# Attention scores in four PSUM banks with one exponential for two of them, and row-maximum products in two banks

**Trace summary.** One profiled execution on the slowest core, in us unless ns is written; L12 is line 12 of the kernel. 1 busy time (PEld: TensorE's weight loads), 2 busy tenths in 40 slices (PEclk: granted clock), 3 DMA queues, 4 the chain that ended last, 5 costly groups with the idle time before them and its releaser, 6 DMA issues. The chain is left out here.

```text
span 979.7 us, 13251 instructions; the slowest of 8 cores (976.4 to 979.7 us)
## 1 busy us (share of the span) xinstructions
PE 953.7 (97%) x4894; PEld 701.9 (72%) x4894; DVE 618.8 (63%) x929; ACT 431.9 (44%) x1006; POOL 300.9 (31%) x225
## 2 busy tenths in 40 slices
PE   5999999999999999999999999999999999999997
PEld 3777888887778888888888888878788544444343
DVE  4889988877854533234242444349899767666795
ACT  3864545445744312221221123154522566666675
POOL 1212232122101222022011201322420599999402
PEclk9999999999999999999999999999999999999999
DMA  8573342224253301111010132497597207010201
GB/s 272 159 196 132 123 150 77 81 71 143 92 156 115 111 26 51 33 43 44 22 43 22 61 91 64 129 138 189 125 193 166 62 1 162 2 43 1 55 1 43
DMA packets 49038, 90.31 MB, mean 92 GB/s; under 512 B 5403, under 2 KB 6151, under 8 KB 48776
## 3 DMA queue, kind: packets, MB, share of 16 engines
q1 hardware_dynamic: 46858, 85.36, 32.5%
q10 hardware_dynamic: 2116, 4.11, 2.1%
HBM read 58.38 MB, written 15.80 MB: 76 GB/s over the span
## 5 line engine op out<-in xcount | busy, mean ns | idle before, releaser
L1422 DVE TENSOR_REDUCE all_mx<-psum 128x1 f32<-128x512 f32 x256 | 160.7, 682 | 50.3 <-PE psum L1403 50.0
L1896 ACT ACTIVATE l_prob<-psum 128x512 f32<-128x512 f32 x256 | 131.6, 614 | 58.6 <-PE psum L1962 58.2
L1229 DVE CAST ff_gh<-ff_g 128x512 fp32r<-128x512 f32 x64 | 30.4, 476 | 187.8 <-ACT ff_g L1193 185.2
L1193 ACT ACTIVATE ff_g<-psum,l_cols 128x512 f32<-128x512 f32 x64 | 44.2, 690 | 235.1 <-PE psum L74 235.0
L1875 POOL TENSOR_TENSOR l_acc<-l_acc,l_prob 128x2048 f32<-128x2048 f32 x27 | 124.6, 4617 | 8.7 <-ACT l_prob L1896 5.6
L72 PE MATMUL psum<-l_rows_hi,l_w_lo 128*128 128x512 f32 x208 | 82.5, 397 | 1.1 <-DVE l_rows_lo L584 1.1
L74 PE MATMUL psum<-l_rows_hi,l_w_hi 128*128 128x512 f32 x208 | 81.3, 391 | 0.0
L73 PE MATMUL psum<-l_rows_lo,l_w_hi 128*128 128x512 f32 x208 | 81.3, 391 | 0.0
L72 PE MATMUL psum<-ff_w_hi,ff_gl 128*128 128x512 f32 x192 | 75.7, 394 | 0.3 <-DVE ff_w_lo L150 0.3
L1962 PE MATMUL psum<-all_qst,all_kst 98*128 98x512 f32 x192 | 74.8, 432 | 0.8 <-ACT l_prob L1896 0.8
L1403 PE MATMUL psum<-all_kst,all_qst 96*128 96x512 f32 x192 | 73.8, 403 | 1.5 <-DVE all_mx L1422 1.3
(11 more groups left out here) (281 smaller groups left out, 2148.3 us busy)
## 6 DMA issues: line engine op xcount, KB each, us to landing
win_sw<-win_ev SPq DMA_DIRECT2D x50, 128.0 KB, 2.1
ff_w_raw<-in_w_ff SPq DMA_DIRECT2D x20, 256.0 KB, 3.0
win_late<-in_x SPq DMA_DIRECT2D x16, 256.0 KB, 2.9
x<-win_late SPq DMA_DIRECT2D x16, 256.0 KB, 2.1
ff_xw<-x SPq DMA_DIRECT2D x16, 256.0 KB, 3.0
ff_xres<-x SPq DMA_DIRECT2D x16, 256.0 KB, 2.6
x<-ff_xo SPq DMA_DIRECT2D x16, 256.0 KB, 2.0
qkv_xw<-x SPq DMA_DIRECT2D x16, 256.0 KB, 6.1
```

Source lines behind the costliest of these rows:

```text
L1193: act.activation(g[:, c_ % 2], ps_f[c_ % 2], ACT.Gelu_apprx_tanh, bias=cols[:, COL["b_ff1"] + c_:COL["b_ff1"] + c_ + 1]).then_inc(gelu_don ...
L1422: dve.tensor_reduce(self.mx[:, p, col:col + 1], self.bank(at), AX.X, ALU.max).then_inc(self.done, 1)
L1896: act.activation(prob[:, kt % RING, h], ps_st[:, count(item, U, HG * kt + h) % BANKS, :], ACT.Exp).then_inc(exp_done, 1)
```

**Old kernel.**

| | us |
|---|---|
| median of three runs (lowest, highest) | 981.38 (980.85, 982.72) |
| the profiled execution | 981.49 |
| span of its slowest core; of all cores | 979.7; 976.4 to 979.7 |
| busy in that span: TensorE matmul | 953.7 (97%) |
| VectorE | 618.8 (63%) |
| ScalarE | 431.9 (44%) |
| GpSimd | 300.9 (31%) |

**Reference program.**

```python
# layer 0: windowed attention (window 128, rotary positions) and a GELU feed-forward,
# with adaptive scales, shifts and gates from the condition
x = _L0_cond_ref(x, cond_1024, ...)
# layer 1: norm, full attention over 2048 keys, 16 heads of 32, then projection and norm
h = _sln(hidden, w, ln_g, ln_b, Wg, bg, Wb, bb)
qkv = (h @ Wqkv.T + bqkv).reshape(B, N, num_heads, hd, 3)
energy = jnp.einsum('bhqd,bhkd->bhqk', q, k)
att = jax.nn.softmax(energy, axis=-1) / D ** 0.5
out = jnp.einsum('bhqk,bhkd->bhqd', att, v)
out = out @ Wp.T + bp
h1 = out + hidden
return _sln(h1, w, ln_g, ln_b, Wg, bg, Wb, bb) + h1
```

**Change tried.** In the first three items of attention the score products have four PSUM banks (0 to 3) in place of three, and one ScalarE instruction takes the exponential of two banks, 1024 columns. The last item keeps single exponentials and three banks. The look-ahead products have two banks (6 and 7) in place of three, in the projections as well as in attention; the outputs of the value products and of the sums move from banks 3 and 4 to 4 and 5, and one of the output phase's banks from 5 to 3. In the order of TensorE the score products of two heads now stand next to each other, and so do look-ahead products that stood between them: of two tiles, with S a score and L a look-ahead product, the order between one group of value products and the next was S L S L, S L S L S S L, S L S, and is S S L L, S S L L S S L, S S L (with three look-ahead products in each tile).

```diff
--- before.py
+++ after.py
@@ -1355,7 +1355,7 @@
 
 
 
-    BANKS = 3
+    BANKS = 2
     HEAD = 3
 
     def __init__(self, nc, mem, early, small, common, KB):
@@ -1803,7 +1803,8 @@
     U = KT * HG
 
     RING = 4
-    BANKS = 3
+    PBANKS = 3
+    BANKS, LAST_BANKS = 4, 3
 
 
     PER_TILE = ([3, 3, 3, 4] * 4 + [3, 3, 1, 1, 1] + [3] * 11 + [3, 3, 1, 1, 1] + [3, 4, 3, 4, 4, 4, 3, 3, 1])
@@ -1833,12 +1834,16 @@
     def count(item, per_item, done):
         return per_item * item + done
 
+    def bank_of(n):
+
+        return n % (BANKS if n < U * END else LAST_BANKS)
+
     with ExitStack() as stack:
         m = Memory(nc, stack, "att", whole)
         kst, qst, v = early.kst, early.qst, early.v
         weights = Weights(m, "w", [(by_rows(dram["wp_t"]), wp)])
         psum = common.psum
-        ps_st, ps_o, ps_sum = psum[:, 0:BANKS, :], psum[:, 3, :], psum[:, 4, :]
+        ps_st, ps_o, ps_sum = psum[:, 0:BANKS, :], psum[:, 4, :], psum[:, 5, :]
         s = m.sem
         dve_done, o_scaled, oh_done = s("dve_done"), s("o_scaled"), s("oh_done")
         score_mm, exp_done, pv_mm, pool_done, sum_mm, rec_done, o_copied, on_done = (s(n) for n in (
@@ -1883,8 +1888,9 @@
 
             act.wait_ge(*before.more["cleared"])
             for item, kt in tiles:
-                for h in range(HG):
-                    wait(act, score_mm, count(item, U, HG * kt + h + 1))
+                together = 2 if item < END else 1
+                for h in range(0, HG, together):
+                    wait(act, score_mm, count(item, U, HG * kt + h + together))
                     if h == 0:
                         wait(act, pv_mm, count(item, KT, kt - RING + 1))
                         old = (kt - RING) % KT
@@ -1893,8 +1899,9 @@
                             wait(act, pool_done, pool_after(of, old))
                         if of == END and old in DVE_SUMS[END]:
                             wait(act, dve_done, dve_after(old))
-                    act.activation(prob[:, kt % RING, h], ps_st[:, count(item, U, HG * kt + h) % BANKS, :], ACT.Exp).then_inc(exp_done, 1)
-                    if kt == 0 and h == 1 and item > 0:
+                    at = bank_of(count(item, U, HG * kt + h))
+                    act.activation(prob[:, kt % RING, h:h + together], ps_st[:, at:at + together, :], ACT.Exp).then_inc(exp_done, together)
+                    if kt == 0 and h == 2 - together and item > 0:
                         copy_out(item - 1)
 
         def vector(dve):
@@ -1955,11 +1962,11 @@
                     if item in (0, 2):
                         pe.wait_ge(early.ones_back[item // 2], 32 if item == 0 else 16)
                     pe.wait_ge(looks.negmax_loaded[item % 2], 32 * (item // 2 + 1))
-                if n < BANKS:
-
-                    pe.wait_ge(before.more["v"], KT - BANKS + n + 1)
-                wait(pe, exp_done, n - BANKS + 1)
-                pe.matmul(ps_st[:, n % BANKS, :], kst[item % 3][:, h, kt * P:(kt + 1) * P], qst[item % 3][:, h, :],
+                if n < PBANKS:
+
+                    pe.wait_ge(before.more["v"], KT - PBANKS + n + 1)
+                wait(pe, exp_done, n - (BANKS if n < U * END else LAST_BANKS) + 1)
+                pe.matmul(ps_st[:, bank_of(n), :], kst[item % 3][:, h, kt * P:(kt + 1) * P], qst[item % 3][:, h, :],
                           start=True, stop=True).then_inc(score_mm, 1)
 
             def add_sums(rhs, start, stop):
@@ -1998,8 +2005,10 @@
                 if item == END:
 
                     beside(pe, kt)
-                looks.tensor(pe, cut[0], cut[1])
+                    looks.tensor(pe, cut[0], cut[1])
                 score(item, kt, 1)
+                if item < END:
+                    looks.tensor(pe, cut[0], cut[1])
                 for m_ in (n - 2, n - 1) if n in PAIR_AT else (n - 1,) if item == END and kt > 0 else ():
                     if tiles[m_][1] in PE_SUMS[tiles[m_][0]]:
                         sums(*tiles[m_])
@@ -2010,9 +2019,9 @@
                 if n not in PAIR_AT:
                     looks.tensor(pe, cut[1], cut[2])
                 score(item, kt, 2)
+                score(item, kt, 3)
                 if n in PAIR_AT:
                     looks.tensor(pe, cut[1], cut[2])
-                score(item, kt, 3)
                 looks.tensor(pe, cut[2], cut[3])
             wait(pe, dve_done, DVE_OPS)
             add_sums(acc[:, END % 2], False, False)
@@ -2052,8 +2061,8 @@
         st = m.at("st", [P, len(BY_DVE), 6], F32, early.gap_at + 256 + D * 4 + 160)
         mv = m.at("mv", [P, len(BY_DVE), 2], F32, early.gap_at + 256 + D * 4 + 224)
 
-        ps_o, ps_sum = common.psum[:, 3, :], common.psum[:, 4, :]
-        ps = [common.psum[:, bank, :] for bank in (5, 6, 7, 0)]
+        ps_o, ps_sum = common.psum[:, 4, :], common.psum[:, 5, :]
+        ps = [common.psum[:, bank, :] for bank in (6, 7, 3, 0)]
         s = m.sem
         const_loaded = s("const_loaded")
         xres_loaded = [s(f"xres_loaded{n}") for n in range(N)]
```

**Outcome.** Run time went up by 2.5%.

The changed kernel takes 1006.2 us (median, 1006.06 to 1007.02) against 981.56 us before: ratio 1.0253 (95% interval 1.0239 to 1.0267), 24.7 us slower. Its profiled execution took 1007.02 us, the span of its slowest core 1005.2 us. Times are of executions in which neither half of the chip ran at a lower granted clock than the other; in the last two experiments cores 0 to 3 did in every execution, of the kernel before too, so those two are compared on cores 4 to 7.

A forecast was written before the change was run, and what follows sets the result against it. The prediction took TensorE to bound attention and the projections. It summed 981.4 - 1 (score banks) + 17 (attention's look-ahead waits) + 5 (projections) to about 1002 us, and predicted 1001 us, range 985 to 1013.

The forecast's parts named there:

- TensorE bounds the projections and attention: Projections and attention: TensorE is busy in every microsecond of both windows, ScalarE in 31.72 of 48 us.
- A bank is held for 1.25 to 1.3 us: Attention, two look-ahead banks: third product waits 0.35 us, the fourth about as long again, 0.7 us for two tiles.
- 15 to 18 us for attention: Attention: look-ahead waits of about 1.05 us over some 20 pairs of tiles with seven look-ahead products add 15 to 18 us.
- VectorE is busy in 11.82 of 13 us of the projections: Projections: with two look-ahead banks VectorE's backlog reaches TensorE sooner, adding 5 us.
- A gain of 1 us from four score banks: Attention: score products' waits for exponentials, 21.2 us, are mostly hidden, so four score banks save 1 us in all.
- The strongest way to the other side: Attention: half of 21.2 us score waits is real, look-ahead stalls hide; near 972 us. Chance of any faster result 0.09.

The follow-up runs named there:

- the last two experiments: Changed kernel with three look-ahead banks in projections and single exponentials: 991.25 us; the same with 256-column reductions in attention: 980.0 us (slowest of cores 4 to 7).

**Why the prediction was right in direction and size, and which of its terms were off.**

The change gives the score products of attention a fourth PSUM bank, makes one exponential of two banks, and takes the third bank from the look-ahead products (the q-k products whose row maxima VectorE reduces for later items). The kernel went from 981.6 to 1006.2 us; 1001 had been forecast, in a range of 985 to 1013. **The main cause is the look-ahead products' lost bank**: the kernel before with two such banks in place of three and nothing else changed takes 1003.9 us, 21.9 of the 24.7 us (981.99 us before, measured beside it).

- *TensorE bounds the projections and attention, so a wait put on it is paid in full.* Right. Each block between two groups of value products got longer by what its look-ahead products wait (two tiles 6.91 us for 6.29), and the last item, which has no look-ahead products, stayed at 45.0 us. By the Trainium skill, "PSUM — Partial Sum Buffer" (Specifications (TRN2)), there are 8 banks per partition: four for scores and two for outputs leave two. No run here shows that number.
- *A bank is held for 1.25 to 1.3 us, so the third and fourth look-ahead product each wait 0.35 us, 0.7 us for two tiles.* Right in mechanism and nearly in size: the trace shows a third product 1.18 us after the first (0.24 us late), a fourth that waits again, and 0.62 us for two tiles with six such products. With reductions of 256 columns (0.42 us in place of 0.68) and still two banks, attention's first item came back from 56.0 to 50.9 us, against 50.0 before.
- *15 to 18 us for attention.* Too high: on core 0, whose clock fell in neither kernel, attention's first three items went from 150.3 to 162.8 us, 12.5 us, and with the bank alone to 161.4 us, 11.1 us. The wait taken for two tiles with six look-ahead products was 0.1 us too long, and the 1.05 us taken for two tiles with seven measured 0.80 us. And 17 pairs of tiles got longer with the bank alone, by 0.4 to 0.9 us, where some 20 had been counted from no row.
- *VectorE is busy in 11.82 of 13 us of the projections, so its backlog reaches TensorE sooner: 5 us.* The wait was right and its size half of what it should have been: they lost 10.2 us with the bank alone and 10.5 with the whole change (core 4), and putting the third bank back for them alone brought them from 145.5 to 134.5 us and the kernel from 1006.2 to 997.3 us. The 5 us had no working behind them, and VectorE's order of work was not read. Of the 10.5 us, 4.5 were lost in the last 60 us or so, where nine tenths of VectorE's busy time are reductions: the look-ahead products wait there 39 times for 10.1 us in all, in the kernel before once for 0.2 us. The other 6.0 us were lost up to the last normalisation of the input rows. There VectorE stands still until GpSimd has made the reciprocal standard deviation, 0.9 us in several places and 2.58 in one, and the reductions behind it wait too; elsewhere they wait behind VectorE's other work. The third bank had been the buffer that let TensorE go on meanwhile. At the pause of 2.58 us TensorE's wait grew from 0.93 to 1.76 us, and at other places waits of 0.3 and 0.5 us came in. How the 6.0 us divide between pauses and other work, no run here separates. The trace before had shown VectorE's pauses (waits of 5.7 us for GpSimd in the projections).
- *A gain of 1 us from four score banks.* Wrong in sign for what was built, four banks with paired exponentials. The four banks without the pairing gained 0.5 us in the first three items (160.9 us against 161.4, both with two look-ahead banks and single exponentials); the loss is the pairing's. The paired exponentials do save ScalarE time (96 of them took 94.1 us; 194 single ones had taken 99.3 us, so 192 some 98.3), but ScalarE is not the engine that sets the time. Where tiles have few look-ahead products, TensorE fills four banks at once and then waits for a whole 1024-column exponential (0.70 us idle at one place): two tiles with two look-ahead products take 5.55 us with paired and 5.14 us with single exponentials, two with none 6.94 and 6.28. Taking the pairing out again brought the second and third item from 107.4 to 110.4 us to 105.3 on every core, 2.1 us less and, where the clock had fallen behind the wait, 3.6 to 5.1. With the projections' bank put back, the same edit took 2.9 us off the slowest of four cores (4.9 us when each is set against the kernel before measured beside it). By the Trainium skill, "Perfetto Trace Analysis" (Optimizing Scalar/DVE Operations), larger operations pay if the engine is saturated, and "If Scalar/Vector aren't saturated, but are causing bubbles on other engines, breaking up instructions may allow work to be completed sooner." The runs here agree: ScalarE was busy in 31.7 of 48 us before, and the smaller instructions were the faster ones.
- *The strongest way to the other side: half of the 21.2 us of score waits is real time, and the kernel ends near 972 us.* It did not happen. The look-ahead waits did not hide, and the score waits held little real time: they fell to 11.3 us with the whole change, but to 7.3 us in the kernel before with two look-ahead banks, three score banks and single exponentials, which is 21.9 us slower; and a fourth score bank gained 0.5 us. The forecast had called them mostly hidden from one block, 13 products in 3.23 us against 3.06 at their pace. Its sum there is loose, as the 0.17 us left over is less than the 0.24 us that it gives to the switch to the next kind of product, but the reading that they were mostly hidden holds.

That the sum (1002 us, forecast as 1001) came out near is in part luck, because two errors met: 6 us too much for attention's look-ahead waits stand against 5 us too little for the projections, and 3 to 4 us of the wrong sign at the exponential make most of what is left to 1006. The two causes named account for the loss within what the runs can tell apart: the bank alone takes the kernel to 1003.9 us, four score banks and the new order with single exponentials leave it at 1003.2 and 1005.2 us (two executions), and the pairing brings it to 1006.2 us. With half-width reductions in attention, three banks in the projections and single exponentials together, the slowest of four cores was at 980.0 us, the kernel before at 981.6 us.

**What to carry to other kernels.**

Before a buffer is taken from one ring to lengthen another, ask of both rings how long one buffer is held (product, reader, hand-over: here 1.2 us) and how soon the producer comes back (here 0.94 us for two products and two others between them): the ring that loses must still cover that hold and its reader's pauses, and those are found in the reader's order of work, not in its busy share. A larger instruction on an engine that was not the bottleneck saved nothing here and handed its buffers back later. A stage should be cut at both ends on the same core before its loss is quoted.

**What the runs showed of the hardware that was not expected.**

- One exponential of 128x1024 from PSUM takes 1.02 us (two back to back 1.95), two of 128x512 take 1.03 back to back (four in 2.06, in the changed kernel with single exponentials): pairing saves 0.04 to 0.05 us of ScalarE for 1024 columns. By the Trainium skill, "ScalarE: Activation LUTs" (What ACT_TABLE_LOAD costs), an activation with immediate scale and bias takes 186 ns and 0.833 ns for each column, and back-to-back ones overlap by about 93 ns. An estimate from that page is 1.04 us for one of 1024 columns, with the trace's 1.02 beside it; the second of two adds 0.93 us, so the overlap agrees too.
- TensorE's clock fell behind short waits at the end of the third item of attention (item 2). After waits of 0.70 and 0.27 us for the paired exponential it read 0.64 for 4.8 us, and items 1 and 2 took 108.9 to 110.4 us on the seven cores with a fall and 107.4 on the one without. With single exponentials all eight cores took 105.3 to 105.4 us, with no fall. The kernel before has a fall near there on four cores too (0.88 between 904 and 918 us; 101.7 to 101.9 us in place of 100.2 to 100.3). By the Trainium skill, "TensorE: Matmul & The Clock Gate" (Part 1: The HAM clock gate (the "warmup" mystery)), the two levels are 1.2 and 2.4 GHz and the gate follows how busy the engine has been; this trace agrees so far as the fall comes behind the idle time. What decides whether it falls stays open: core 0 of the changed kernel had the same waits of 0.70 and 0.28 us and no fall.
